# Expert choice on two partitions and on ScalarE, two layer-norm affine steps folded into weights, and a new list of steps

**Profiler page.** How to read it: one execution, slowest core, us unless ns; L and a number is a source line. 1 busy time by engine, 2 the same in 40 slices (tenths; PEclk the granted TensorE clock), 3 DMA queues, 4 the chain that set the end, 5 groups by cost and what they waited for, 6 DMA issues and landing times. The chain is left out here.

```text
span 2535.5 us, 35146 instructions
## 1 busy us (share of the span) xinstructions
PE 2293.9 (90%) x13210; PEld 1360.5 (54%) x13210; DVE 2332.0 (92%) x2219; ACT 1625.4 (64%) x2758; POOL 493.0 (19%) x292
## 2 busy tenths in 40 slices
PE   5779999999999999999999999999999999999875
PEld 4345555555555555555555555555555555555442
DVE  2999999999999999999999999999999999999941
ACT  2457666667766666766666776666677666667642
POOL 0221212222121222121122212122221212221210
PEclk8899999999999999999999999999999999999986
DMA  3332333323233332333332323233233333322200
GB/s 116 125 129 101 131 108 118 123 87 132 106 130 109 107 119 102 124 114 120 118 107 103 117 104 133 106 128 114 87 131 106 130 109 107 129 92 108 87 9 11
DMA packets 69116, 275.01 MB, mean 108 GB/s; under 512 B 8539, under 2 KB 30948, under 8 KB 65252
## 3 DMA queue, kind: packets, MB, share of 16 engines
q1 hardware_dynamic: 66900, 268.55, 29.7%
q0 software_dynamic: 2048, 4.23, 0.6%
HBM read 258.52 MB, written 14.23 MB: 108 GB/s over the span
## 5 line engine op out<-in xcount | busy, mean ns | idle before, releaser
L968 DVE TENSOR_TENSOR_SCAN hst<-dec,hst 128x1544 f32<-128x1544 f32 x256 | 859.0, 3366 | 2.4 <-POOL hst L341 2.3
L578 PE MATMUL yp<-hst,ident_s 128*128 128x386 f32 x2048 | 730.8, 499 | 12.3 <-DVE hst L980 12.2
L341 POOL TENSOR_TENSOR hst<-dtu,bc_rep 128x772 f32<-128x772 f32 x128 | 368.1, 2876 | 1880.1 <-DVE mark_s L1002 1781.9
L468 ACT ACTIVATE dec<-dt,a_neg 128x384 f32<-128x384 f32 x1024 | 541.1, 605 | 46.4 <-DVE hst L968 37.0
L578 PEld LDWEIGHTS yp<-hst,ident_s 128*128 128x128 f32 x2048 | 379.1, 191 | 286.6 <-issue 39.7
L980 DVE TENSOR_TENSOR hst<-hst,bc_rep 128x1544 f32<-128x1544 f32 x256 | 456.8, 1785 | 0.1
L953 DVE TENSOR_TENSOR hst<-dtu,bc_rep 128x1544 f32<-128x1544 f32 x192 | 358.1, 1879 | 0.3
L495 ACT ACTIVATE pT<-ap 128x1544 f32<-128x1544 f32 (+1 forms) x128 | 186.3, 1455 | 235.1 <-PE ap L578 235.1
L1003 DVE TENSOR_REDUCE negm<-ap 128x8 f32<-128x1544 f32 (+1 forms) x128 | 225.0, 1758 | 23.9 <-issue 23.9
L578 PE MATMUL fe<-x,tap_s 128*128 128x386 f32 x512 | 177.4, 499 | 6.1 <-DVE x L835 6.1
L578 PE MATMUL fe<-x_t,tokw_s 112*128 112x128 f32 x1344 | 168.5, 283 | 2.0 <-ACT dt L437 1.7
(11 more groups left out here) (148 smaller groups left out, 2961.2 us busy)
## 6 DMA issues: line engine op xcount, KB each, us to landing
bc_rep<-bc_scratch SPq DMA_DIRECT2D x256, 772.0 KB, 5.2
x_t<-in_xh SPq DMA_DIRECT2D x32, 1176.0 KB, 10.1
h_scratch<-h_new SPq DMA_DIRECT2D x32, 193.0 KB, 2.6
h_res<-h_scratch SPq DMA_DIRECT2D x32, 193.0 KB, 5.4
out<-outb SPq DMA_DIRECT2D x32, 193.0 KB, 2.2
wsel<-in_wexp POOLq DMA_DIRECT2D x64, 64.5 KB, 2.1
h_new<-in_txt SPq DMA_DIRECT2D x32, 128.0 KB, 5.4
bc_scratch<-xd SPq DMA_DIRECT2D x32, 48.2 KB, 1.5
```

What stands on the lines that cost most here:

```text
L341: pool.tensor_tensor(hst[:, c % SLOTS, j0:j0 + HALF, :], dtu[:, par, half:half + 1, :].to_broadcast([128, HALF, W]), bc_rep[:, g % 2, 0, j ...
L468: last = A(dec[:, slot, j, :, 1:T], src, ACT.Exp, scale=a_neg[:, k:k + 1])
L578: return pe.matmul(out_ps, lhsT, rhs, start=first, stop=last)
L968: V.tensor_tensor_scan(x, dec[:, slot, :, :, :].rearrange("p j b t -> p (j b t)"), x, 0.0, ALU.mult, ALU.add).then_inc(s["scan_done"], 1)
```

**Timings so far.**

- time, median of 3 runs: 2538.3 us (2537.08 to 2540.64)
- profiled execution, its own time: 2537.42 us
- profiled execution, span: 2535.5 us
- PE busy: 2293.9 us (90%)
- DVE busy: 2332.0 us (92%)
- ACT busy: 1625.4 us (64%)
- POOL busy: 493.0 us (19%)
- mean granted PE clock: 0.977 of full speed
- DMA: 275.01 MB, mean 108 GB/s

**Reference program.**

```
h = concat(tokens(x) * pos_embed, txt)            # 64 samples, 65 + 128 = 193 tokens, 128 features
def attn_block(x):                                # x = layernorm(h)
    m  = mamba(x)                                 # 256 channels, 16 states, scan over the tokens
    h1 = ln(m + x) * ln1_g + ln1_b
    o  = softmax(q k^T / 4) v                     # 8 heads of 16; q, k, v from h1
    h2 = ln(o @ Wo + bo + h1) * ln2_g + ln2_b
    return ln(gelu(h2 @ w1 + b1) @ w2 + b2 + h2) * ln3_g + ln3_b
h = h + attn_block(layernorm(h))
x = layernorm(h)
scores = softmax(mean(x, tokens) @ Wg + bg)       # 16 experts
idx    = argmax(scores)
out    = h + scores[idx] * (x @ We[idx] + be[idx])
```

**Change tried.** Steps moved from VectorE to ScalarE, affine folding, a new list.

Logits, maxima and indices of the two samples lie on two partitions. The softmax sum comes from the accumulator of the exponential, the gate is exp(-ln(sum)), and token sums, gate copy and gated biases are made by ACT. PE adds the logit bias. g1, e1, g2 and e2 (the affine parameters of LN1 and LN2) are multiplied into the weights and biases ahead of the loop; the residual paths use centering matrices scaled by g1 and g2. ORDER and its lags are replaced.

```diff
-    ("K x", 2), ("C bc 2", 3), ("K txt", 1), ("C bc 3", 3), ("E out", 6), ("E store", 6), ("F bcst", 2),
...
-    ("E4 rstd", 4), ("A max10", 3), ("E4 xm", 4), ("A s11", 3), ("E msum", 4), ("A max11", 3), ("E lg", 4),
-    ("C sum 6", 2), ("E top", 4), ("F dtl", 1), ("A mt1", 3), ("E lge", 4), ("E gate", 4), ("A qaug1", 3),
-    ("E gbm", 4), ("A st10", 3), ("C scan 7", 2), ("K mm0", 0), ("A pr10", 3), ("K mm1", 0), ("A st11", 3),
-    ("E gbc", 4), ("F dts", 1), ("A pr11", 3), ("C hc 7", 2), ("E y2", 4), ("K mm2", 0), ("F dtu", 1), ("A pv1", 3),
...
+    ("A o0", 2), ("C dec 7", 1), ("C drv 7a", 1), ("E4 xm", 3), ("A s11", 2), ("E msum", 3), ("F poly0", 0),
+    ("A max11", 2), ("E lg", 3), ("C drv 7b", 1), ("C sum 5", 1), ("E lgs", 3), ("F sp_l", 0), ("E top", 3),
+    ("C hc 6", 1), ("E lge", 3), ("A mt1", 2), ("F sp_q", 0), ("E gbm", 3), ("K mm0", -1), ("A qaug1", 2),
+    ("C scan 7", 1), ("E gbc", 3), ("A st10", 2), ("C sum 6", 1), ("A pr10", 2), ("F poly1", 0), ("A st11", 2),
+    ("F dtl", 0), ("K mm1", -1), ("A pr11", 2), ("F dts", 0), ("E y2", 3), ("F dtu", 0), ("A pv1", 2), ("C hc 7", 1),
...
+            def token_sums(e, _):
+                act.wait_ge(s["ln4_out"], e + 1)
+                for b in range(PAIR):
+                    last = A(sq4[:, b * T:b * T + T], xm[:, b, :], ACT.Copy, accum_out=msum[:, b:b + 1])
+                last.then_inc(s["msum_done"], 1)
+
+            def mean_logits(e, _):
+                act.wait_ge(s["lg_mm"], e + 1)
+                need(act, "idx_done", e)
+                A(lg[:, :], fe[0:PAIR, 0, 0:E], ACT.Copy, scale=1.0 / T).then_inc(s["lg_done"], 1)
+
             def expert(e, _):
-                act.wait_ge(s["lgm_done"], PAIR * e + PAIR)
-                A(lge[:, :, :], lgm[:, :, :], ACT.Exp).then_inc(s["lge_done"], 1)
+                act.wait_ge(s["top_done"], e + 1)
+                A(top_neg[:, :], top8[:, 0:1], ACT.Copy, scale=-1.0).then_inc(s["neg_done"], 1)
+                act.wait_ge(s["neg_done"], e + 1)
+                A(lge[:, :], lg[:, :], ACT.Exp, bias=top_neg[:, :], accum_out=den2[:, :]).then_inc(s["lge_done"], 1)
+                act.wait_ge(s["lge_done"], e + 1)
+                A(ln_den[:, :], den2[:, :].to_broadcast([PAIR, 128]), ACT.Ln).then_inc(s["gate_done"], 1)
+
+            def gate_copy(e, _):
+                act.wait_ge(s["gb_mm"], e + 1)
+                A(gate_b[:, :], fe[:, 0, W:W + PAIR], ACT.Exp, scale=-1.0).then_inc(s["gb_done"], 1)
+
+            def gate_bias(e, _):
+                act.wait_ge(s["gb_done"], e + 1)
+                act.wait_ge(s["wsel_in"], 16 * PAIR * (e + 1))
+                for b in range(PAIR):
+                    last = A(gated_b[:, b:b + 1], wsel[:, b, D:D + 1], ACT.Identity, bias=col("e3"),
+                             scale=gate_b[:, b:b + 1])
+                last.then_inc(s["gbias_done"], 1)
...
+            mm(ap[0:1, 1, 0:D], col("e1"), vw_s[:, :]).then_inc(s["vrow_mm"], 1)
+            for g in range(2 * GRP):
+                mm(ap[:, 0, 3 + g:4 + g], qkw_s[:, g, :], col("e1"))
+            for j in range(FC):
+                last = mm(ap[:, 0, 7 + j:8 + j], w1_s[:, j, :], col("e2"))
+            pe.wait_ge(s["vrow_done"], 1)
+            for g in range(GRP):
+                last = mm(ap[:, 1, g:g + 1], vrow[:, g, :, :].rearrange("p a b -> p (a b)"), unit_s[0:1, :])
+            last.then_inc(s["vrow_mm"], 1)
+            pe.wait_ge(s["bv_done"], 1)
             for g in range(GRP):
                 mm(ap[:, 0, 0:1], ow_s[:, g, :], col("bv", g), g == 0, False)
+            mm(ap[:, 0, 0:1], center_w[:, :], col("e1"), False, False)
             mm(ap[:, 0, 0:1], center_w[:, :], col("bo"), False, True)
-            mm(ap[:, 0, 1:2], center_w[:, :], col("b2"))
+            mm(ap[:, 0, 1:2], center_w[:, :], col("e2"), True, False)
+            mm(ap[:, 0, 1:2], center_w[:, :], col("b2"), False, True)
             mm(ap[:, 0, 2:3], center_w[:, :], col("e3")).then_inc(s["bias_mm"], 1)
             pe.wait_ge(s["prep_done"], 1)
+            pe.wait_ge(s["folded"], 8)
...
-                mm(ap[:, 0, 0:W], center_w[:, :], h1[:, par, :], True, False)
+                mm(ap[:, 0, 0:W], res1_s[:, :], h1[:, par, :], True, False)
...
-                mm(fe[:, 0, 0:W], center_w[:, :], h2[:, :], True, False)
+                mm(fe[:, 0, 0:W], res2_s[:, :], h2[:, :], True, False)
...
-                for b in range(PAIR):
-                    last = mm(fe[0:1, 0, b * E:b * E + E], msum[:, b:b + 1], wg_s[:, :])
-                last.then_inc(s["lg_mm"], 1)
+                mm(fe[0:PAIR, 0, 0:E], msum[:, :], wg_s[:, :], True, False)
+                mm(fe[0:PAIR, 0, 0:E], count_s[:, :], bg_s[:, 0, :], False, True).then_inc(s["lg_mm"], 1)
...
-                mm(fe[:, 0, W:W + PAIR], ones_s[:, :], gate[:, :]).then_inc(s["gb_mm"], 1)
+                mm(fe[:, 0, W:W + PAIR], ln_den[:, :], ident_s[0:PAIR, 0:PAIR]).then_inc(s["gb_mm"], 1)
...
+            V.wait_ge(s["scaled_done"], 3)
+            stt(col("bq", 0, GRP), ap[:, 0, 3:3 + GRP], HD ** -0.5, col("bq", 0, GRP), ALU.mult, ALU.add
+                ).then_inc(s["folded"], 1)
+            V.tensor_tensor(col("bk", 0, GRP), ap[:, 0, 3 + GRP:3 + 2 * GRP], col("bk", 0, GRP), ALU.add
+                            ).then_inc(s["folded"], 1)
+            V.tensor_tensor(col("b1", 0, FC), ap[:, 0, 7:7 + FC], col("b1", 0, FC), ALU.add).then_inc(s["folded"], 1)
+            for w, g in ((qkw_s[:, :, :].rearrange("p a b -> p (a b)"), "g1"), (vw_s[:, :], "g1"),
+                         (w1_s[:, :, :].rearrange("p a b -> p (a b)"), "g2")):
+                V.tensor_scalar(w, w, col(g), None, ALU.mult).then_inc(s["folded"], 1)
+            V.tensor_scalar(res1_s[:, :], center_w[:, :], col("g1"), None, ALU.mult).then_inc(s["folded"], 1)
+            V.tensor_scalar(res2_s[:, :], center_w[:, :], col("g2"), None, ALU.mult).then_inc(s["folded"], 1)
...
-                stt(cen1[:, :], ap[:, 3, 0:W], col("g1"), rstd1[:, :], ALU.mult, ALU.mult).then_inc(s["ln1_nrm"], 1)
-                newton(1, a, h1[:, par, :], ap[:, 2, 0:W], cen1[:, :], cen1[:, :]).then_inc(s["h1_scaled"], 1)
-                V.wait_ge(s["h1_scaled"], a + 1)
-                V.tensor_scalar(h1[:, par, :], cen1[:, :], col("e1"), None, ALU.add).then_inc(s["ln1_out"], 1)
+                stt(cen1[:, :], ap[:, 3, 0:W], -0.5, rstd1[:, :], ALU.mult, ALU.mult).then_inc(s["ln1_nrm"], 1)
+                newton(1, a, h1[:, par, :], ap[:, 2, 0:W], cen1[:, :], h1[:, par, :]).then_inc(s["ln1_out"], 1)
...
-                stt(cen[:, :], ap[:, 0, 0:W], bo_c, sq2[:, :], ALU.add, ALU.mult).then_inc(s["ln2_nrm"], 1)
-                V.wait_ge(s["ln2_nrm"], e + 1)
                 need(V, "f2_mm", e)
-                V.tensor_scalar(h2[:, :], cen[:, :], col("g2"), col("e2"), ALU.mult, ALU.add).then_inc(s["ln2_out"], 1)
+                stt(h2[:, :], ap[:, 0, 0:W], bo_c, sq2[:, :], ALU.add, ALU.mult).then_inc(s["ln2_out"], 1)
...
-            def pool_tokens(e, _):
-                V.wait_ge(s["ln4_out"], e + 1)
-                V.tensor_reduce(msum[:, :], xm[:, :, :], AX.X, ALU.add).then_inc(s["msum_done"], 1)
-
             def top(e, _):
-                V.wait_ge(s["lg_mm"], e + 1)
-                stt(lg[:, :, :], fe[0:1, 0, 0:PAIR * E].rearrange("p (b e) -> p b e", b=PAIR), 1.0 / T, bg_s[:, :, :],
-                    ALU.mult, ALU.add).then_inc(s["lg_done"], 1)
                 V.wait_ge(s["lg_done"], e + 1)
                 need(V, "wsel_in", 16 * PAIR * e)
                 need(V, "top_read", e)
-
-                V.tensor_copy(lg_seen[:, :, :], lg[:, :, :])
-                for b in range(PAIR):
-                    V.max(top8[:, b, :], lg[:, b, :]).then_inc(s["top_done"], 1)
-                for b in range(PAIR):
-                    V.wait_ge(s["top_done"], PAIR * e + b + 1)
-                    V.tensor_scalar(lgm[:, b, :], lg[:, b, :], top8[:, b, 0:1], None,
-                                    ALU.subtract).then_inc(s["lgm_done"], 1)
-                    V.max_index(idx8[:, b, :], top8[:, b, :], lg[:, b, :]).then_inc(s["idx_done"], 1)
-
-            def gate_out(e, _):
-
-                V.wait_ge(s["lge_done"], e + 1)
-                V.tensor_reduce(den2[:, :], lge[:, :, :], AX.X, ALU.add).then_inc(s["den_done"], 1)
-                V.wait_ge(s["den_done"], e + 1)
-                V.reciprocal(gate[:, :], den2[:, :]).then_inc(s["gate_done"], 1)
-
-            def gate_copy(e, _):
-                V.wait_ge(s["gb_mm"], e + 1)
-                V.tensor_copy(gate_b[:, :], fe[:, 0, W:W + PAIR]).then_inc(s["gb_done"], 1)
-
-            def gate_bias(e, _):
-                V.wait_ge(s["gb_done"], e + 1)
-                V.wait_ge(s["wsel_in"], 16 * PAIR * (e + 1))
-                for b in range(PAIR):
-                    last = stt(gated_b[:, b:b + 1], wsel[:, b, D:D + 1], gate_b[:, b:b + 1], col("e3"), ALU.mult, ALU.add)
-                last.then_inc(s["gbias_done"], 1)
```

(95 more changed lines are left out.)

**Outcome.** The kernel now needs 1.2% less time.

The changed kernel takes 2510.89 us, median of 4 runs (2505.95 to 2512.81), against 2539.47 us before: a ratio of 0.9884, 95% interval 0.9866 to 0.9903. It is 28.6 us faster, where 79 us were forecast, and lies above the stated range.

What follows compares the result with a forecast made beforehand. The prediction took DVE to bound the kernel, then PE and DVE hindering each other at 71.5 us a pair. 32 pairs times 2.5 us is 80; 2538 - 80 + 3 gives 2461, stated as 2460 us, range 2435 to 2498.

Steps and rivals of the forecast that it cites:

- DVE is the fullest engine and the period follows it: In the steady stretch DVE is busy 71.9 of 74.0 us a pair and sets the period; PE is busy 69.7.
- DVE is relieved of 3.4 us a pair: On DVE: 2.2 us from token sum, affine steps, subtractions and gated biases, 1.2 us from seven or eight tiny operations.
- PE and DVE hinder each other at 71.5 us: Per pair, PE's 69.7 busy us plus waits and DVE's 70.6 us meet at 71.5 us, winning 2.5 us, not 3.4.
- ACT has room for 2 us: ACT takes two sums over 193 columns and some five tiny operations, about 2 us, within 24 idle us a pair.
- Filling and draining gain nothing, folding costs 3 us: Outside the steady pairs, filling and draining stay 167 us; folding the weights ahead of the loop adds about 3 us.

**Why the prediction missed: right in direction, a third of the size.**

**DVE is the fullest engine and the period follows it: the first half right, the second only in part.** The kernel before had DVE busy 72.4 of 74.5 us a pair. But with the new work and the old list DVE was busy only 70.2 us and a pair still took 74.25 us, so even there the period did not follow DVE's busy time; no run cut DVE or PE alone in the kernel before. What speaks for DVE there is a disturbance. Now and then TensorE's granted clock fell to half (1.2 GHz) for 3.4 us, which costs PE 1.7 us of matmuls; PE was busy all of that time, and 95% (before) and 86% (after) of the 7 us ahead of it. In windows of the kernel before and of the kernel after:

```profile
918.80:922.10 3.30, 3.30 (x6) 1.71 (x7) 3.30 (x2) 3.30 (x7) 0.00 (x0) 0.50 0.00 0
```

```profile
1211.50:1214.90 3.40, 3.40 (x6) 1.87 (x7) 3.40 (x3) 2.47 (x5) 0.00 (x0) 0.50 0.96 256
```

The product with silu(z), once in a pair, in stretches that hold such dips, one in the kernel before and three in the kernel after:

```profile
L986 DVE TENSOR_TENSOR ypd<-yp,zs x5: 960/961/962, 1169.4 to 1467.5; 128x772 f32<-128x772 f32 x5
```

```profile
L1043 DVE TENSOR_TENSOR ypd<-yp,zs x5: 961/962/962, 1166.4 to 1464.5; 128x772 f32<-128x772 f32 x5
```

Before, four intervals are 298.1 us, 0.2 more than 4 x 74.47: of the lost 1.7 us nearly all vanish in PE's waits. After, they are also 298.1 us, 5.0 more than 4 x 73.28: 1.7 us for each dip, paid in full. So at the place where the dips fall PE had slack before and has none after. In each kernel they fall at one place of the pair, 47 us behind this product before and 45 us after, so this says nothing of other places.

**DVE is relieved of 3.4 us a pair: too large.** Its busy time fell by 1.7 us. First, the recorded durations of short instructions overlap: what went of the steps between logit scaling and index search was 1.1 us by its durations, but the stretch from the first of these steps to the operation behind them shrank only from 1.07 to 0.35 us. Summed from each start to the next, 2.9 us went. Second, 1.2 us came back with the new list. The largest parts are read off the rows: the attention product on DVE takes 1.30 us for 0.53 beside POOL's residual add; one of the eight scans takes 0.7 us more beside a drive on POOL, while the six drives on DVE take 0.8 less together; and four dt steps that used to be spread stand back to back, three of them waiting for the one ahead. With the old list 0.7 us came back as well.

**PE and DVE hinder each other at 71.5 us: the step that failed.** It allowed PE 1.8 us of waits over 69.7 busy. PE is busy 70.05 us and waits 3.2: together the 73.3 us of a pair. PE works through its steps in the order of the list, and the waits stand there: 0.9 us for the attention product, 0.8 and 0.2 for softmax tiles from ACT, 0.6 for the first layer norm, 0.5 for the token sums that ACT now makes. The main cause of the small gain is this: once DVE was relieved, PE's chain of work and waits set the period, and only 1.2 us of a pair were won. With two of DVE's products with C halved, which took 1.4 us a pair more off DVE, the period stayed at 73.27 us. With a third of the token matmuls left out, which took 1.5 us off PE, it fell to 72.56 us, and PE's waits for ACT's softmax tiles grew from 1.0 to 1.8 us. With both cuts it was 72.57 us. DVE still counts where PE waits for it: holding POOL's add back until DVE reads PSUM took the product from 1.30 to 0.53 us, PE's wait went, and the kernel took 2483.9 instead of 2510.9 us. That one placement was worth nearly as much as the whole change had brought. With it the period is 72.5 us, still 1 us above the forecast. What sets it then, past the waits for ACT's softmax tiles (1.0 us a pair), for the first layer norm (0.6) and for the token sums (0.5) that remain, stays open.

The page "SBUF — State Buffer" of the Trainium skill, section "Who interferes with whom", states that a VectorE instruction with two inputs in SBUF (the on-chip memory that holds the tiles) contends with a GpSimd instruction that reads SBUF, and that the order of issue decides which of the two is blocked. The traces agree: the scan and the product each have two inputs in SBUF. The scan, issued ahead of POOL's add, kept its 3.37 us, the 1.0-us add spanned 3.2 us, and the product issued behind the add grew by 0.77 us.

**ACT has room for 2 us: right in kind.** It took 2.8 us, with 0.19 us for each reading of the accumulator and 0.38 for each gated bias, and is busy 53.3 of 73.3 us. Yet PE waits 0.5 us for the token sums that ACT makes, where it waited 0.2 us for DVE's.

**Filling and draining gain nothing, folding costs 3 us: both sizes wrong, and they nearly cancel by luck.** Folding delayed the first token matmuls by 6.3 us and the first product with silu(z) by 9.0. The time from the last such product to the end fell from 106.6 to 97.3 us; with the new work alone it is 107.3 us, with the new list alone 104.9, and why only both together shorten it stays open. The 167 us for both ends rest on the period of 74.0 us; with the true 74.47 they are 152 us. And PE stood 2.2 us behind DVE by the forecast's own row, not 2.3, which changes nothing. Left out were the clock dips: they took 7.4 us of the gain.

**The change of the list: the forecast gave it no price.** It was decisive. With the new work but the old list the kernel took 2536.9 us against 2539.3 us, no gain clear of the noise: of the 2.2 us that DVE was busy less in a pair, 2.0 became idle time. With the old work and the new list it took 2625.0 us. Only together they gave 28.6 us. Which moved step of the list does it was not tried.

**What to carry to other kernels.**

Work taken off the fullest engine is worth only the distance to the next chain, and that chain's length is its busy time plus the waits that stand in its order of steps, read one by one; here that left 1.2 us of the 3.4 that were forecast. Price short instructions from start to start, not by duration. After any reordering look at which GpSimd work now runs beside VectorE work with two SBUF inputs: one wait that moved a 1-us add was worth 27 us. And to see which engine binds, cut an amount from each in turn, alone and together, and read from the trace how much the cut really took.

**What the runs showed that was not expected.**

- A clock dip that costs PE 1.7 us lengthened a pair by 0.2 to 0.3 us in the kernel before and by 1.7 us in the kernel after: the same disturbance, nearly free where PE has slack.
- With a constant in place of a one-column tile as the scalar, three layer-norm operations on DVE over 386 columns took 0.54 to 0.55 us instead of 0.61.
- The accumulator of an activation is read by an instruction of its own, 0.187 us on ACT.
- A scan on DVE that started while POOL was at a drive took 4.06 us; the other seven took 3.34 to 3.37.
